# TensorE's expert loop: 12 written-out double units as three turns of an engine loop

**Profiler page.** How to read it: one execution, slowest core, us unless ns; L and a number is a source line. 1 busy time by engine, 2 the same in 40 slices (tenths; PEclk the granted TensorE clock), 3 DMA queues, 4 the chain that set the end, 5 groups by cost and what they waited for, 6 DMA issues and landing times.

```text
span 862.7 us, 27918 instructions
## 1 busy us (share of the span) xinstructions
PE 773.0 (90%) x8480; PEld 548.9 (64%) x8480; DVE 567.2 (66%) x1823; ACT 436.8 (51%) x1032; POOL 527.5 (61%) x753
## 2 busy tenths in 40 slices
PE   4699999999999999999999999981499889998894
PEld 3466666666666666666666666651378778776673
DVE  4767777777777777777777777747356555553352
ACT  3366666666666666666666666551142233222231
POOL 4776777677767776777677767752524455445311
PEclk8799999999999999999999999996699999999798
DMA  5776677667875787678768876715412222222110
GB/s 165 196 197 183 166 198 199 193 165 192 205 187 163 197 212 215 179 204 217 211 177 208 209 219 167 191 50 195 132 44 66 60 86 73 72 68 86 40 31 8
DMA packets 103240, 129.94 MB, mean 151 GB/s; under 512 B 12974, under 2 KB 89800, under 8 KB 102665
## 3 DMA queue, kind: packets, MB, share of 16 engines
q1 hardware_dynamic: 96744, 115.98, 50.1%
q0 software_dynamic: 5600, 12.87, 5.0%
q10 hardware_dynamic: 832, 0.27, 0.2%
HBM read 93.94 MB, written 36.06 MB: 151 GB/s over the span
## 4 chain that ended last, share of the span: by engine, by line
PE 87%; issue 5%; DVE 3%; POOL 2%; DMA 1%; ACT 0%; ACTq 0%; POOLq 0%; DVEq 0%
PE ps L1474 12%; PE ps L1454 12%; PE ps L1244 10%; PE ps L1209 9%; PE ps L1203 8%; PE ps L1260 8%; PE ps L1274 8%; PE ps L1183 5%; PE ps L1295 4%; PE ps L1323 3%; PE ps L1309 2%; PE ps L1298 1%; PE ps L1439 1%; PE ps L1194 1%; PE ps L1316 1%
## 5 line engine op out<-in xcount | busy, mean ns | idle before, releaser
L912 ACT ACTIVATE arena_b<-ps 128x448 f32<-128x448 f32 (+1 forms) x384 | 194.2, 541 | 120.2 <-PE ps L1203 87.5
L1643 DVE CUSTOM_DVE_ANT_0 arena_w<-ps,arena_w 112x375 bf16<-112x375 f32 x256 | 140.3, 548 | 77.5 <-PE ps L1183 72.6
L1070 ACT ACTIVATE arena_b<-ps,b_sb 128x256 f32<-128x256 f32 (+1 forms) x168 | 62.8, 439 | 156.2 <-PE ps L1454 102.8
L1643 DVE CUSTOM_DVE_ANT_0 arena_b<-ps,arena_w 112x375 bf16<-112x375 f32 x256 | 140.0, 547 | 0.0
L1209 PE MATMUL ps<-arena_b,arena_w 128*128 128x448 bf16 x384 | 131.6, 357 | 0.4 <-DVE arena_b L1654 0.4
L1203 PE MATMUL ps<-arena_b 128*128 128x224 f16 x768 | 131.8, 260 | 0.0
L1474 PE MATMUL ps<-arena_w,arena_b 128*128 x840 | 106.1, 278 | 18.9 <-issue 17.9
L1454 PE MATMUL ps<-arena_b,w_parts 128*128 128x256 f16 (+1 forms) x1008 | 107.2, 259 | 3.4 <-issue 3.1
L1474 PEld LDWEIGHTS ps<-arena_w,arena_b 128*128 128x128 f16 x840 | 80.6, 99 | 40.7 <-issue 30.4
L1454 PEld LDWEIGHTS ps<-arena_b,w_parts 128*128 x1008 | 88.9, 99 | 17.6 <-issue 5.5
L1203 PEld LDWEIGHTS ps<-arena_b 128*128 128x128 f16 x768 | 72.5, 98 | 42.5 <-issue 6.5
(11 more groups left out here) (204 smaller groups left out, 1275.6 us busy)
## 6 DMA issues: line engine op xcount, KB each, us to landing
arena_b<-k_spill SPq DMA_DIRECT2D x128, 192.0 KB, 4.0
arena_b<-in_L_ffn_W SPq DMA_DIRECT2D x64, 256.0 KB, 4.7
arena_b<-q_spill SPq DMA_DIRECT2D x128, 112.0 KB, 4.4
k_spill<-arena_b SPq DMA_DIRECT2D x32, 384.0 KB, 2.5
arena_b<-in_ctx SPq DMA_DIRECT2D x32, 375.0 KB, 5.0
arena_w<-in_x SPq DMA_DIRECT2D x64, 112.0 KB, 4.7
q_spill<-arena_w SPq DMA_DIRECT2D x32, 224.0 KB, 2.1
rows<-arena_w SPq DMA_DIRECT2D x32, 224.0 KB, 2.3
```

The source lines that it names most:

```text
L912: nc.scalar.activation(probsT[u % PROB_BUFFERS][0:n], scoreT_bank[c][0:n, 0:QUAD * T], ACT.Exp, scale=1.0 / SCALE_SCORES).then_inc(probs_r ...
L1070: last = nc.scalar.activation(h_act[g % H_BANKS][:, i * n:(i + 1) * n], ps[:, 1 + g % H_BANKS, i * n:(i + 1) * n], ACT.Silu, bias=b1_sb[:, ...
L1643: nc.vector.tensor_tensor_reduce(out=masked_scores[r % 2], in0=shared_bank[r][0:T, 0:S], in1=mask_bias, scale=-1.0, scalar=3.4e38, op0=ALU ...
```

**Old kernel.**

| | before |
|---|---|
| median of 3 runs | 862.65 us (860.95 to 865.72) |
| profiled execution, its time and span | 864.4 us, span 862.7 us |
| PE busy | 773.0 us (90%), 8480 matmuls |
| DVE, POOL, ACT busy | 567.2, 527.5, 436.8 us |
| chain that ended last | PE 87%, issue 5%, DVE 3% |
| instruction queue q8 | 37 packets, 0.61 MB |
| mean granted TensorE clock | 0.961 |

**Task.**

```python
x = x + xattn(ctx, ctx, layernorm(x), mask, ...)      # x: 32 x 112 x 256
def ffn(x, rms_w, gate_w, W1, b1, W2, b2):            # on layernorm(x), E = 8, F = 1024
    xn = x * rsqrt(mean(x * x) + 1e-6) * rms_w
    scores = softmax(xn @ gate_w.T)
    for e in range(8):
        ye = silu(xn @ W1[e] + b1[e]) @ W2[e] + b2[e]
        out = where(argmax(scores) == e, ye, out)
    return out * max(scores)
x = x + ffn(layernorm(x), ...)
```

**Patch.** TensorE's program runs units 1 to 12 (with the outputs of units 0 to 11) as an engine loop of three turns of four units; unit 0, unit 13 and the single units stay written out. In the loop, semaphore counts and the index of the expert's number depend on the turn's register, and the expert's number is loaded twice a unit, once for `hidden` and once for `outputs`. So that no count that is waited for is zero or less, `y_biased` starts at `Y_FREE` = 2, and `outputs` waits on it for every tile. The other engines' expert programs stay written out. Five semaphores are merged into others.

```diff
+FFN_UNROLL = 4
+Y_FREE = 2
@@ SyncE, for each unit
-                    sp.wait_ge(y_biased, tiles_through(u - 2))
+                    sp.wait_ge(y_biased, Y_FREE + tiles_through(u - 2))
@@ TensorE
-            def hidden(u, e):
-                n = P * len(unit_tiles(u))
+            def hidden(u, shift, e, chunks, n, following):
                 pe.wait_ge(x_low_ready, u + 1)
-                for q, g in enumerate(unit_chunks(u)):
-                    if g >= H_BANKS:
-                        pe.wait_ge(h_activated, g - H_BANKS + 1)
+                for q, g in enumerate(chunks):
+                    if shift is not None or g >= H_BANKS:
+                        pe.wait_ge(h_activated, g - H_BANKS + 1 + (0 if shift is None else shift))
...
-            def outputs(u, e):
+            def outputs(tiles, chunks, n, e, tile_shift, chunk_shift):
                 for i, t in enumerate(tiles):
-                    if t >= 2:
-                        pe.wait_ge(y_biased, t - 1)
-                    for q, g in enumerate(unit_chunks(u)):
-                        pe.wait_ge(h_low_ready, g + 1)
+                    pe.wait_ge(y_biased, t - 1 + Y_FREE + tile_shift)
+                    for q, g in enumerate(chunks):
+                        pe.wait_ge(h_low_ready, g + 1 + chunk_shift)
...
+            def expert_of(u):
+                return pe.value_load(unit_expert[0:1, u:u + 1] if isinstance(u, int) else unit_expert[0:1, bass.ds(u, 1)],
+                                     min_val=0, max_val=EXPERTS - 1)
+            def unit(u):
+                n = P * len(unit_tiles(u))
+                def following():
+                    if u + 1 < UNITS_FFN:
+                        transpose_rows(u + 1, unit_tiles(u + 1), 0, u + 1)
+                hidden(u, None, expert_of(u), unit_chunks(u), n, following)
+            def unit_outputs(u):
+                outputs(unit_tiles(u), unit_chunks(u), P * len(unit_tiles(u)), expert_of(u), 0, 0)
+            def looped_unit(i, k):
+                u = i * FFN_UNROLL + (k + 1)
+                tiles_turned, chunks_turned = i * (2 * FFN_UNROLL), i * (4 * FFN_UNROLL)
+                def following():
+                    transpose_rows(u + 1, (2 * k + 4, 2 * k + 5), i, u + 1)
+                hidden(u, chunks_turned, expert_of(u), range(4 * k + 4, 4 * k + 8), 2 * P, following)
+                outputs((2 * k, 2 * k + 1), range(4 * k, 4 * k + 4), 2 * P, expert_of(i * FFN_UNROLL + k),
+                        tiles_turned, chunks_turned)
-            transpose_rows(0)
-            last_expert = None
-            for u in range(UNITS_FFN):
-                expert = pe.value_load(unit_expert[0:1, u:u + 1], min_val=0, max_val=EXPERTS - 1)
-                hidden(u, expert)
-                if u == 1:
-                    pe.wait_ge(w2_split_ready, B)
-                    pe.wait_ge(w2_loaded, 16 * (B - DIRECT) // 4)
-                if u > 0:
-                    outputs(u - 1, last_expert)
-                last_expert = expert
-            outputs(UNITS_FFN - 1, last_expert)
+            transpose_rows(0, unit_tiles(0), 0, None)
+            unit(0)
+            pe.wait_ge(w2_split_ready, B)
+            pe.wait_ge(w2_loaded, 16 * (B - DIRECT) // 4)
+            looped = (DOUBLES - 2) // FFN_UNROLL * FFN_UNROLL
+            with pe.Fori(0, looped // FFN_UNROLL) as i:
+                for k in range(FFN_UNROLL):
+                    looped_unit(i, k)
+            for u in range(1 + looped, UNITS_FFN):
+                unit(u)
+                unit_outputs(u - 1)
+            unit_outputs(UNITS_FFN - 1)
@@ VectorE, ahead of its expert units
+            dve.sem_inc(y_biased, Y_FREE)
```

More of the change, by code:

```diff
@@ L365, in build @@
         bk_scaled = sem("bk_scaled")
-        gate_bias_added = sem("gate_bias_added")
         wq_scaled = sem("wq_scaled")
-        bq_scaled = sem("bq_scaled")
         wv_split = sem("wv_split")
@@ L385, in build @@
         x_tail_loaded = sem("x_tail_loaded")
-        mask_cleared = sem("mask_cleared")
         mask_loaded = sem("mask_loaded")
@@ L486, in build @@
         N_CONST_POOL = 2
-        N_MEMSETS = 15
+        N_MEMSETS = 16
         R_KEEP, R_MASK_BIAS, R_MASK_KEYS = 2, 3, 3 + QUADS
@@ L512, in _ @@
             sp.dma_start(b1_rows, b1.rearrange("e (f p) -> (e f) p", p=P)).then_inc(b1_loaded, 16)
-            sp.wait_ge(mask_cleared, 1)
+            sp.wait_ge(const_dve, 1)
             for g in range(QUADS):
@@ L1033, in _ @@
             normalize_queries(1, 1)
-            act.wait_ge(bq_scaled, 1)
+            act.wait_ge(wq_scaled, 2)
             queries_high(0)
@@ L1427, in _, with transpose_rows @@
             mm.then_inc(tokens_found, 1)
-            def transpose_rows(u):
-                tiles = unit_tiles(u)
+            def transpose_rows(u, tiles, turn, low):
                 n = P * len(tiles)
                 for i, t in enumerate(tiles):
-                    pe.wait_ge(xs_loaded[t % XS_BUFFERS], 16 * (t // XS_BUFFERS + 1))
-                    if u > 0 and i == 0:
-                        pe.wait_ge(x_low_ready, u)
+                    pe.wait_ge(xs_loaded[t % XS_BUFFERS], 16 * (turn + t // XS_BUFFERS + 1))
+                    if i == 0 and low is not None:
+                        pe.wait_ge(x_low_ready, low)
                     for j in range(DT):
@@ L1456, in hidden @@
                                                         ].rearrange("p o f -> p (o f)"),
-                                               x_parts[u % 2][:, x_part, k, 0:n], start=k == 0 and p == 0,
-                                               stop=k == DT - 1 and p == len(PASSES) - 1)
+                                               x_parts[(g // 4 if n == 2 * P else u) % 2][:, x_part, k, 0:n],
+                                               start=k == 0 and p == 0, stop=k == DT - 1 and p == len(PASSES) - 1)
                     mm.then_inc(h_ready, 1)
-                    if q == 0 and u + 1 < UNITS_FFN:
-                        transpose_rows(u + 1)
-            def outputs(u, e):
-                tiles = unit_tiles(u)
-                n = P * len(tiles)
+                    if q == 0:
+                        following()
+            def outputs(tiles, chunks, n, e, tile_shift, chunk_shift):
                 for i, t in enumerate(tiles):
-                    if t >= 2:
-                        pe.wait_ge(y_biased, t - 1)
-                    for q, g in enumerate(unit_chunks(u)):
-                        pe.wait_ge(h_low_ready, g + 1)
+                    pe.wait_ge(y_biased, t - 1 + Y_FREE + tile_shift)
+                    for q, g in enumerate(chunks):
+                        pe.wait_ge(h_low_ready, g + 1 + chunk_shift)
                         for c in range(BANK // n):
@@ L1498, in _ @@
+            unit_outputs(UNITS_FFN - 1)
         @block.vector
         def _(dve):
-            dve.memset(mask_rows, 0.0).then_inc(mask_cleared, 1)
+            dve.memset(mask_rows, 0.0).then_inc(const_dve, 1)
             for i in range(2):
@@ L1542, in scale_queries @@
                 nc.vector.tensor_scalar(wq_sb, wq_in, SCALE_Q * DH ** -0.5, None, ALU.mult).then_inc(wq_scaled, 1)
-                nc.vector.tensor_scalar(bq_sb, bq_sb, SCALE_Q * DH ** -0.5, None, ALU.mult).then_inc(bq_scaled, 1)
+                nc.vector.tensor_scalar(bq_sb, bq_sb, SCALE_Q * DH ** -0.5, None, ALU.mult).then_inc(wq_scaled, 1)
             def spread_biases():
@@ L1618, in first_gate_bias @@
                 nc.vector.tensor_tensor(gate_logits[:, 0, :], gate_logits[:, 0, :], gate_bias, ALU.add
-                                        ).then_inc(gate_bias_added, 1)
+                                        ).then_inc(bvo_ready, 1)
             def queries_stats(b, parity, half):
@@ L1682, in add_residual @@
                 if not st.in_loop and b == 0:
-                    dve.wait_ge(gate_bias_added, 1)
+                    dve.wait_ge(bvo_ready, 2)
                 nc.vector.tensor_tensor(logits, tail_bank[0:T, D:WO_COLS], logits, ALU.add).then_inc(gate_added, 1)
@@ L1741, in _ @@
             split_weights(wv_loaded, 16, wv_parts, wv_in, SCALE_V, wv_split)
-            dve.wait_ge(bq_scaled, 1)
+            dve.wait_ge(wq_scaled, 2)
             queries_low(0)
@@ L1881, in add_y @@
                                                    in1=b2_rep[u % 2], op0=ALU.mult, op1=ALU.add).then_inc(y_biased, 1)
-                    dve.wait_ge(y_biased, t + 1)
+                    dve.wait_ge(y_biased, Y_FREE + t + 1)
                     dve.wait_ge(score_loaded[t % XS_BUFFERS], 16 * (t // XS_BUFFERS + 1))
```

**After the run.** The kernel now needs 0.93% more time.

The changed kernel takes 873.16 us (median of 21 runs, 865.1 to 878.71) beside 863.43 us for the kernel before on the same chips (21 runs, 859.69 to 872.0). The ratio is 1.0093, with a 95% interval of 1.0069 to 1.0117: slower by 0.9%, some 8 us. The forecast was 857 us. The semaphores that the change merges into others are three (`bq_scaled`, `gate_bias_added`, `mask_cleared`), not five.

The account below looks back on a forecast made before the run. TensorE was taken to set the pace, with matmuls nearly back to back. Gaps lost in turns two and three, two returns and the exit summed to -7.5 + 1.1 + 1.0 = -5.4 us, giving 857.2 us; range 850 to 865 us.

Parts of the forecast that it names:

- The expected gain: In units 1 to 12, turns two and three of the loop lose their TensorE gaps: -7.5 us.
- A program that comes in too late: TensorE's gaps amid matmuls, about 1.2 us a double unit, 11.2 us in the loop's stretch, read as late code.
- Waited for nothing that the profile shows: TensorE's only gaps in a double unit, about 1.2 us, have no wait that the profile shows.
- The second load and the counts should hide under queued matmuls: On TensorE, the expert number's second load and counts in registers hide as the attention's do; no time added in the sum.
- A body of about 400 matmuls is kept between turns: The loop's four units, 400 matmuls, stay kept between turns like the attention loop's body of about 410.
- The return: At the loop's two returns, 0.53 us each as in the attention's loop, 1.1 us added.
- the exit: Behind the loop, where code is new, 1 us added, estimated from the longest gap of a unit.
- The strongest way to the other side: Register counts and addresses, or too long a body, limit TensorE's sequencer: twelve units gain 0.5 us each, about 869 us; slower: 0.17.

**Why the prediction was wrong.**

The forecast was 857 us, faster by 0.65%; the change is slower by 0.93% (0.69 to 1.17). The expected gain was never there, since the gaps that the loop was to close do not come from the program's fetch. The loss comes in the main from the second load of the expert's number, which the change puts on TensorE's sequencer for every unit: with 17 of the 21 added loads taken out again and the loop kept, the kernel took 863.05 beside 859.78 us, 1.0025 (0.9996 to 1.0054) of before, where the whole change took 1.0093 (1.0069 to 1.0117).

1. **"A program that comes in too late" was the step that failed first.** The forecast took gaps of 1.2 us a double unit, 11.2 us in all, for late code and expected two thirds of them to vanish once the code was kept. The code is kept (0.13 MB less on the instruction queue, and no packet on it in turns two and three), and the gaps of the twelve units rose to 18.0 us. They belong to GpSimd's gathers: with the gathers replaced by plain loads of another engine (which leaves the rows unsorted) and TensorE's program written out, the gaps fell to 0.0 us and the kernel to 824.45 us, 0.9587 (0.9548 to 0.9627) of before. A fetch that the gathers' traffic delays is not the cause either, since the gaps stand in turns two and three, where nothing is fetched. The trace of before showed the place already. In ten of the twelve units there are gaps; they began 0.8 to 2.4 us after the start of the unit's second score gather and ended 0.6 to 1.1 us behind the end of the scatter that followed it. "Waited for nothing that the profile shows" tells no cause. The Trainium skill, page "Runtime: NRT & Kernel Launch", section "Instruction fetch mechanics", has code fetched ahead in blocks of 16 KiB at a cost that is mostly hidden; the trace agrees, with packets of 16,384 bytes whose absence saved nothing here.

2. **"The second load and the counts should hide under queued matmuls" failed in the single units.** There a matmul is short (24 of them in some 2.2 us), and the sequencer has hardly a lead over the engine: the first register instruction for a late unit's outputs runs 0.1 us before their first matmul, in every trace. So each load stands in the time in full: 8.0 us a unit in place of 7.3. With the gathers replaced in both forms, this is 4.8 us of the span. With the second load alone added to the written-out program the kernel took 863.07 beside 859.78 us, 1.0044 (1.0024 to 1.0063).

3. **It failed in the double units too, in the executions traced only with loop and second load together.** The twelve double units from the third on took 157.7 us after and 151.5 before. With the second load alone (150.5 us) or the loop with hardly any second load (149.0 us) they did not grow; with both but the single units spared they took 158.3 us, and the kernel was 1.0058 (1.0025 to 1.0090) of before. Without gathers, loop and written program take the same 130.9 us, so the growth goes with the gathers. Part of it is the clock: behind gaps of about 1 us the granted clock fell to the lower level for a stretch, which took 1.7 of the 6.2 us after, and some 3.4 of the 6.8 us with the single units spared. What makes the rest is not shown. The lead of the sequencer is shorter, as one would expect: in most units the first register instruction for the outputs ran 1.8 us before their first matmul in the kernel before, and 1.1 us in the changed one. But with the second load alone it ran 1.2 us before, and the units did not grow; so this lead by itself does not explain the growth.

4. **What was right.** A body of about 400 matmuls is kept between turns. The return cost even less than the 0.53 us taken over from the attention's loop, and the exit less than the 1 us allowed for it: 0.0 us for both where no gather disturbs. The strongest way to the other side, which the forecast put at about 869 us within a chance of 0.17 for slower, had twelve units that gain 0.5 us each by work on the sequencer. The twelve units measured did grow by 0.5 us each (6.2 us); that the single units would pay too, it did not have. It weighed too little because the forecast priced the load's second copy at nothing, while the load's parts were in the trace: 0.30 us for the load, 0.15 and 0.02 us for its check, once a unit.

5. **What stays open.** Why gathers by GpSimd, or the rows of three that they form with the scatters, slow TensorE's issue to steps of 0.72 us is not settled; replacing the gathers shows only that the gaps go with them. The shares of the single and the double units in the 8 us are not settled either. The ratios have intervals of some 0.2 to 0.3% to either side and cannot tell whether load and loop cost more together than one by one. The two profiled executions of before and after differ by 1.5 us ahead of the third double unit, 6.2 us in the double units and only 0.3 us from the first single unit to the last matmul (62.8 and 63.1 us). There the execution of before lost time of its own: in its first single units the granted clock was 0.50 to 0.54 in three stretches of together 9.4 us, the first two behind gaps of 0.84 and 1.16 us.

**What to carry to other kernels.**

Where an engine idles for "issue", ask which other engine's work lines up with the gaps before blaming the program's own code; a packet count on the instruction queue is no stall. An engine's sequencer is a resource like the engine: a load into a register is free only while the sequencer is ahead, so keep a loaded number in its register instead of loading it again, and price the additions in the stage where the lead is smallest. When two executions are compared stretch by stretch, compare the granted clock of each stretch first, since a gap can cost more than its own length.

**What the runs showed of the hardware.**

- GpSimd's indirect gathers cost this kernel 35 us of 860 (824.45 beside 859.78 us with plain loads of the same sizes issued by SyncE), by slowing TensorE's issue and by coming in later at the start. The 35 scatters, which stayed on GpSimd and then stood alone, left no gap in the double units.
- While gathers and scatters follow each other, TensorE's sequencer itself is slow: two of its register instructions came 1.4 us apart (712.94 and 714.35 us), where four undisturbed ones came 0.12 us apart.
- Behind two gaps of about 1 us, 48 matmuls took 7.07 in place of 5.40 us, at a granted clock of 0.57 over the first 3.6 us. Gaps as long did not always bring the clock down: behind 1.06 and 1.05 us, 34 matmuls took 3.87 us at full clock.
- A load of one number from SBUF into a register of TensorE's sequencer took 0.30 us and delayed the matmuls behind it by 0.65 us with its check. The Trainium skill, page "DMA: Bandwidth & Descriptors", section "Latency and other measured facts", gives a floor of about 600 ns for a `tensor_load`, without saying from which memory; the record of it here is 297 to 312 ns, and only the whole gap comes near that figure.
- The page "Advanced Engine Details and Errata" of the Trainium skill, section "Sequencer Loop", has control instructions run by the sequencer while engine instructions are queued. The double units without gathers agree: eight loads in four units and no idle time at all.
